# Gated cross-attention in split float32: the first batch's gate weights placed later and multiplied from halves, and eps as a column of the residual buffer

### Which function is being tuned?

```python
# x: (8, 512, 512) float32, memory: (8, 1601, 256), W_mem: (512, 256), W_gate: (512, 1024)
memory_proj = jnp.einsum('bme,de->bmd', memory, W_mem)
scores = jnp.einsum('bnd,bmd->bnm', hidden_states, memory_proj) / jnp.sqrt(jnp.float32(D))
attn = jax.nn.softmax(scores, axis=-1)
memory_context = jnp.einsum('bnm,bmd->bnd', attn, memory_proj)
gate_input = jnp.concatenate([hidden_states, memory_context], axis=-1)
gate = jax.nn.sigmoid(jnp.einsum('bnf,df->bnd', gate_input, W_gate) + b_gate)
fused = hidden_states + gate * memory_context
return _rmsnorm(fused, norm_w)     # fused * rsqrt(mean(fused**2) + 1e-6) * norm_w
```

### Which lines change?

The `WG2T` groups are transposed behind score tiles 7, 8, 9 and 10 (before 5, 7, 9, 11), and are now split into halves like the others, into eight of the ten slices of `p_lo` (2 to 9), which hold nothing else at that time. The V products are made of three fp32r matmuls for each k, and the first is in two parts, k = 0 and 1 ahead of the spreading of the maximum and k = 2 and 3 behind it. As `x_raw` no longer holds the transposed W_gate2, the load of the second batch's x waits for `pe_xt` only. `fused` has a 513th column that holds sqrt(eps * D), so that the sum of squares contains eps; it stands behind the buffers that TensorE reads. GpSimd's addition of eps is gone everywhere. In the tail tile 2 is scaled by VectorE (`output(B - 1, 2)`), where before GpSimd multiplied by `norm_rows` and ScalarE by the root.

```diff
-        fused = sb("fused", [P, NT, D])
-        squares_out = sb("squares_out", [P, D])
...
         ident = sb("ident", [P, P])
+        fused = sb("fused", [P, NT, D + 1])
+        squares_out = sb("squares_out", [P, D + 1])
         ones = sb("ones", [P, 1])
...
+        wg2t_hi, wg2t_lo = p_lo[:, 2 : 2 + DT, :], p_lo[:, 2 + DT : 2 + 2 * DT, :]
-        wg_raw = [
-            (gate, fused)[i // 2][:, 2 * (i % 2) : 2 * (i % 2) + 2, :].rearrange("p a f -> p (a f)")
-            for i in range(DT)
-        ]
+        wg_raw = [(gate, fused)[i // 2][:, 2 * (i % 2) : 2 * (i % 2) + 2, 0:D] for i in range(DT)]
...
-        WG2T_AT = [5, 7, 9, 11]
+        WG2T_AT = [7, 8, 9, 10]
...
 sync:
-            sp.wait_ge(pe_wt, V[-1] + 1)
+            sp.wait_ge(pe_xt, DT)
             load_x(1)
...
-                if j % 2 == 0:
-                    sp.wait_ge(tail_done, j // 2 + 1)
-                else:
-                    sp.wait_ge(out_done, NT * (B - 1) + j // 2 + 1)
+                if j == 0:
+                    sp.wait_ge(tail_done, 1)
+                else:
+                    sp.wait_ge(out_done, NT * (B - 1) + j)
...
 tensor, weights(g, ks=range(DT)):
-                        pe.wait_ge(wt_split_hi, WG2T[0] + 1)
+                        pe.wait_ge(wt_split_lo, WG2T[0] + 1)
...
-                    for k in range(DT):
-                        last = nc.tensor.matmul(dst[:, :], w_raw[:, k, c * P : (c + 1) * P], x_raw[:, k, :],
-                                                start=(k == 0), stop=(k == DT - 1))
+                    cs = slice(c * P, (c + 1) * P)
+                    for k in ks:
+                        last = product(dst[:, :], [(w_hi[:, k, cs], w_lo[:, k, cs], wg2t_hi[:, k, :], wg2t_lo[:, k, :])],
+                                       start=(k == 0), stop=(k == DT - 1))
...
-                    pe.wait_ge(wt_split_hi, WG2T[-1] + 1)
+                    pe.wait_ge(wt_split_lo, WG2T[-1] + 1)
                     for g in WG1T:
                         weights(g)
                     transpose_max(b)
-                    weights(V[0])
+                    weights(V[0], range(0, 2))
                     spread_max(b, first)
+                    weights(V[0], range(2, DT))
                     weights(V[1])

-                    pe.wait_ge(wt_split_lo, len(WT) + len(WG1T))
+                    pe.wait_ge(wt_split_lo, len(WT) + len(WG2T) + len(WG1T))
...
 scalar:
-                nc.scalar.activation(squares_out[:, :], fused[:, j, :], ACT.Square, scale=float(D) ** -0.5,
+                nc.scalar.activation(squares_out[:, :], fused[:, j, 0 : D + 1], ACT.Square, scale=float(D) ** -0.5,
                                      accum_out=sq_sum[:, j : j + 1]).then_inc(squares_done, 1)
...
-                    for g in [*WG1T, V[0]]:
+                    for g in WG1T:
                         weights(g)
...
-                        if t == 1:
-                            weights(V[1])
+                        if t < len(V):
+                            weights(V[t])
...
-            act.wait_ge(normed_by_pool, 1)
-            scale_by_root(2)
...
 vector (weights(g) also splits WG2T; V[0] and V[1] as on scalar):
+                    for t in (2 * p, 2 * p + 1):
+                        if first and t in WG2T_AT:
+                            weights(WG2T[WG2T_AT.index(t)])
...
             add_x(B - 1, 3)
+            dve.wait_ge(root_done, B + 2)
+            output(B - 1, 2)
             scale_by_norm(3)
...
 gpsimd, root(b) and tail_root(j) alike:
-                nc.gpsimd.tensor_tensor(mean_sq[:, :], sq_sum[:, :], eps_cols[:, :], ALU.add).then_inc(mean_done, 1)
-
-                pool.wait_ge(mean_done, b + 1)
-                nc.gpsimd.tensor_tensor(r_rms[:, :], mean_sq[:, :], minus_half[:, :], ALU.pow).then_inc(root_done, 1)
+                nc.gpsimd.tensor_tensor(r_rms[:, :], sq_sum[:, :], minus_half[:, :], ALU.pow).then_inc(root_done, 1)
...
-            nc.gpsimd.memset(eps_cols[:, :], EPS).then_inc(ready_half, 1)
+            nc.gpsimd.memset(fused[:, :, D : D + 1], math.sqrt(EPS * D)).then_inc(ready_half, 1)
...
-            pool.wait_ge(fused_done, NT * (B - 1) + 3)
-            nc.gpsimd.tensor_tensor(gate[:, 2, :], fused[:, 2, :], norm_rows[:, :], ALU.mult).then_inc(normed_by_pool, 1)
             tail_root(2)
             tail_root(3)
```

More of the change, by code:

```diff
@@ L26 @@
+import math
 from contextlib import ExitStack
@@ L122, in xattn_kernel @@
         sq_sum = sb("sq_sum", [P, NT])
-        mean_sq = sb("mean_sq", [P, NT])
         r_rms = sb("r_rms", [P, NT])
         minus_half = sb("minus_half", [P, NT])
-        eps_cols = sb("eps_cols", [P, NT])
+        wg2t_hi, wg2t_lo = p_lo[:, 2 : 2 + DT, :], p_lo[:, 2 + DT : 2 + 2 * DT, :]
         w_raw = x_again[:, :, :].rearrange("p a (k c) -> p (a k) c", c=C)
-        wg_raw = [
-            (gate, fused)[i // 2][:, 2 * (i % 2) : 2 * (i % 2) + 2, :].rearrange("p a f -> p (a f)")
-            for i in range(DT)
-        ]
+        wg_raw = [(gate, fused)[i // 2][:, 2 * (i % 2) : 2 * (i % 2) + 2, 0:D] for i in range(DT)]
         bank = [ctx.enter_context(nc.psum_tensor(f"bank{i}", [P, 512], F32)) for i in range(8)]
@@ L198, in xattn_kernel @@
         z_done, gated, fused_done = sem("z_done"), sem("gated"), sem("fused_done")
-        mean_done, root_done, out_done = sem("mean_done"), sem("root_done"), sem("out_done")
+        root_done, out_done = sem("root_done"), sem("out_done")
         ready_half = sem("ready_half")
-        normed, normed_by_pool, tail_done = sem("normed"), sem("normed_by_pool"), sem("tail_done")
+        normed, tail_done = sem("normed"), sem("tail_done")
         p_added = sem("p_added")
@@ L303, in store @@
                 sp.wait_ge(out_done, NT * b + j + 1)
-                sp.dma_start(out[b, j * P : (j + 1) * P, :], fused[:, j, :]).then_inc(fused_free[j], 16)
+                sp.dma_start(out[b, j * P : (j + 1) * P, :], fused[:, j, 0:D]).then_inc(fused_free[j], 16)
             def iteration(b, last):
@@ L343, in _ @@
             for i in range(DT):
-                sp.dma_start(wg_raw[i], wg[i * P : (i + 1) * P, :]).then_inc(in_wg, 16)
+                sp.dma_start(wg_raw[i], wg[i * P : (i + 1) * P, :].rearrange("p (a f) -> p a f", a=2)).then_inc(in_wg, 16)
             sp.dma_start(bias_rows[:, :], b_gate.partition_broadcast(P)).then_inc(in_rows, 16)
@@ L369, in _ @@
             for j in range(NT):
-                if j % 2 == 0:
-                    sp.wait_ge(tail_done, j // 2 + 1)
-                else:
-                    sp.wait_ge(out_done, NT * (B - 1) + j // 2 + 1)
-                sp.dma_start(out[B - 1, j * P : (j + 1) * P, :], fused[:, j, :]).then_inc(fused_free[j], 16)
+                if j == 0:
+                    sp.wait_ge(tail_done, 1)
+                else:
+                    sp.wait_ge(out_done, NT * (B - 1) + j)
+                sp.dma_start(out[B - 1, j * P : (j + 1) * P, :], fused[:, j, 0:D]).then_inc(fused_free[j], 16)
             for j in range(NT):
@@ L592, in weighted, with weights @@
                     last.then_inc(pe_u, 1)
-            def weights(g):
+            def weights(g, ks=range(DT)):
                 if g in WG2T and g > WG2T[0]:
@@ L619, in weights @@
                             half, k = (0, g - WG1T[0]) if g in WG1T else (1, g - WG2T[0])
-                            src = tile_columns(wg_raw[i][:, half * D : (half + 1) * D], k, DT)
+                            src = tile_columns(wg_raw[i][:, half, :], k, DT)
                         last = nc.tensor.transpose(to, src, ident[:, :])
-                last.then_inc(pe_wt, 1)
+                if ks[-1] == DT - 1:
+                    last.then_inc(pe_wt, 1)
             def iteration(b, first, last):
@@ L652, in iteration @@
                 if first:
-                    pe.wait_ge(wt_split_lo, len(WT) + len(WG1T) + len(V))
+                    pe.wait_ge(wt_split_lo, V[-1] + 1)
                 else:
@@ L787, in scale_by_root @@
                 act.wait_ge(root_done, B + j)
-                nc.scalar.activation(fused[:, j, :], gate[:, j, :], ACT.Copy,
+                nc.scalar.activation(fused[:, j, 0:D], gate[:, j, :], ACT.Copy,
                                      scale=r_rms[:, j : j + 1]).then_inc(tail_done, 1)
@@ L820, in weights @@
                 elif g in WG2T:
-                    dst = x_raw[:, g - WG2T[0], :]
+                    dst = wg2t_hi[:, g - WG2T[0], :]
                 elif g in WT:
@@ L1048, in transpose_next @@
                         if first:
-                            dve.wait_ge(wt_split_lo, 8)
+                            dve.wait_ge(wt_split_lo, V[-1] + 1)
                         else:
@@ L1066, in gate_ctx @@
                 dve.wait_ge(fused_free[j], 16 * (b + 1))
-                nc.vector.scalar_tensor_tensor(fused[:, j, :], gate[:, j, :], 1.0, ctx_bank(j, tail)[:, :],
+                nc.vector.scalar_tensor_tensor(fused[:, j, 0:D], gate[:, j, :], 1.0, ctx_bank(j, tail)[:, :],
```

(16 more changed lines are left out.)

### What did one profiled run look like?

One profiled execution on the slowest core, in us unless ns is written; L12 is line 12 of the kernel. 1 busy time (PEld: TensorE's weight loads), 2 busy tenths in 40 slices (PEclk: granted clock), 3 DMA queues, 4 the chain that ended last, 5 costly groups with the idle time before them and its releaser, 6 DMA issues.

```text
span 544.0 us, 8854 instructions
## 1 busy us (share of the span) xinstructions
PE 533.3 (98%) x2420; PEld 436.6 (80%) x2420; DVE 480.4 (88%) x758; ACT 315.9 (58%) x601; POOL 148.0 (27%) x127
## 2 busy tenths in 40 slices
PE   8899999999999999999999999999999999999994
PEld 7776888888888888888888888888888888888883
DVE  3779958899799997999978998989979999789967
ACT  4575636566465664666465763656556575557523
POOL 0005610065002540036200660015400263004703
PEclk9999999999999999999999999999999999999999
DMA  9855363621576207841278214762068510301033
GB/s 225 262 118 92 96 107 88 113 59 41 141 159 104 93 7 170 175 107 39 85 127 171 76 39 125 161 114 72 25 159 169 120 49 30 125 30 40 1 117 116
DMA packets 185861, 56.37 MB, mean 104 GB/s; under 512 B 161756, under 2 KB 175592, under 8 KB 185844
## 3 DMA queue, kind: packets, MB, share of 16 engines
q1 hardware_dynamic: 185316, 55.64, 43.7%
q10 hardware_dynamic: 528, 0.52, 0.3%
HBM read 46.15 MB, written 8.39 MB: 100 GB/s over the span
## 4 chain that ended last, share of the span: by engine, by line
PE 93%; SPq 3%; DMA 2%; DVE 1%; issue 0%; ACTq 0%; POOLq 0%; POOL 0%; DVEq 0%; ACT 0%
PE bank L387 21%; PE bank L389 21%; PE bank L388 21%; PE bank L586 8%; PE bank L587 8%; PE bank L588 8%; DMA fused<-in_L_xattn_W_gate_dram 2%; SPq L262 2%; PE bank L607 1%; PE bank L489 1%; PE bank L621 1%; PE bank L462 1%; PE bank L474 1%; PE bank L570 1%; DMA x_again<-in_x_dram 1%; PE bank L569 1%
## 5 line engine op out<-in xcount | busy, mean ns | idle before, releaser
L1229 POOL TENSOR_TENSOR psum_rows<-psum_rows,p_tmp 128x512 f32<-128x512 f32 (+1 forms) x88 | 122.9, 1397 | 71.6 <-ACT p_tmp L755 70.0
L919 DVE TENSOR_TENSOR p_lo<-p_tmp,p_hi 128x512 fp32r<-128x512 f32 (+1 forms) x104 | 92.6, 891 | 5.5 <-ACT p_hi L716 5.4
L1229 POOL TENSOR_TENSOR psum_rows<-p_tmp 128x512 f32<-128x512 f32 x8 | 10.4, 1297 | 275.2 <-ACT p_tmp L755 275.2
L755 ACT ACTIVATE p_tmp<-s 128x512 f32<-128x512 f32 (+1 forms) x104 | 64.5, 626 | 30.5 <-DVE s L960 29.3
L387 PE MATMUL bank<-q_hi,mt_hi 128*128 128x512 f32 (+1 forms) x208 | 81.9, 394 | 0.0
L389 PE MATMUL bank<-q_hi,mt_lo 128*128 128x512 f32 (+1 forms) x208 | 81.3, 391 | 0.0
L388 PE MATMUL bank<-q_lo,mt_hi 128*128 128x512 f32 (+1 forms) x208 | 81.2, 390 | 0.0
L586 PE MATMUL bank<-p_hi,mem_hi 128*128 128x512 f32 (+1 forms) x196 | 76.4, 390 | 0.0
L587 PE MATMUL bank<-p_lo,mem_hi 128*128 128x512 f32 (+1 forms) x196 | 76.4, 390 | 0.0
L588 PE MATMUL bank<-p_hi,mem_lo 128*128 128x512 f32 (+1 forms) x196 | 76.3, 390 | 0.0
L716 ACT ACTIVATE s<-bank 128x512 f32<-128x512 f32 (+1 forms) x104 | 62.0, 596 | 19.5 <-PE bank L389 19.1
(11 more groups left out here) (98 smaller groups left out, 1031.0 us busy)
## 6 DMA issues: line engine op xcount, KB each, us to landing
mem_raw<-in_ctx_dram SPq DMA_DIRECT2D x48, 256.0 KB, 3.1
mem_blocks<-in_ctx_dram SPq DMA_DIRECT2D x64, 136.0 KB
x_again<-in_x_dram SPq DMA_DIRECT2D x32, 256.0 KB, 2.7
out_dram<-fused SPq DMA_DIRECT2D x32, 256.0 KB, 2.1
x_raw<-in_x_dram SPq DMA_DIRECT2D x112, 64.0 KB, 2.0
mem_blocks<-in_ctx_dram SPq DMA_DIRECT2D x56, 64.0 KB, 2.0
x_raw<-in_x_dram SPq DMA_DIRECT2D x4, 256.0 KB, 5.1
gate<-in_L_xattn_W_gate_dram SPq DMA_DIRECT2D x2, 512.0 KB, 5.6
```

Of the source, the lines that this page charges most:

```text
L755: nc.scalar.activation(p_tmp[0:r, t % TMP_RING, :], s[0:r, t, :], ACT.Exp, scale=float(D) ** -0.5).then_inc(exp_done, 1)
L919: return nc.vector.tensor_tensor(dst, src, hi.bitcast(F32), ALU.subtract)
L1229: nc.gpsimd.tensor_tensor(psum_rows[0:r, :], a, p_tmp[0:r, t % TMP_RING, :], ALU.add).then_inc(p_added, 1)
```

### What were the times without the change?

| | |
|---|---|
| median of 3 runs | 545.03 us |
| the profiled execution's own time | 546.02 us |
| its span in the profile | 544.0 us |
| TensorE (PE) busy | 533.3 us, 98% |
| VectorE (DVE) busy | 480.4 us, 88% |
| ScalarE (ACT) busy | 315.9 us, 58% |
| GpSimd (POOL) busy | 148.0 us, 27% |
| granted TensorE clock, mean | 0.998 of full speed |
| chain that ended last | PE 93%, DMA issues 3%, DMA 2%, DVE 1% |

### What did the forecast say?

TensorE was taken to bound the kernel almost everywhere (busy 98% of the span); -1.4 - 1.3 + 0.3 - 1.0 - 0.3 = -3.7 us gave 541.3 us, between 540.0 and 543.3.

### Faster or slower?

The edit hardly moved the run time (-0.45%).

The changed kernel takes 542.93 us (median of 8 runs, 542.81 to 543.42); the kernel before, run beside it, 545.28 us (median of 8 with the three above, 544.39 to 547.01). The ratio is 0.9955, 95% interval 0.9942 to 0.9968, about 2.4 us less. The spread of the changed kernel is 0.6 us, that of the kernel before 2.6 us.

What follows compares the result with a forecast made beforehand.

Steps and rivals of the forecast that it cites:

- wait for W_gate gone: First batch: two more score tiles come ahead of the first gate-weight transposes, so TensorE's 1.39 us wait vanishes, -1.4 us.
- V products from halves, less the new wait: First batch: both V products as twelve products from halves, -1.3 us; VectorE's four more splits make TensorE wait, +0.3 us.
- tail: Behind TensorE's last product: tile 3's gating starts 1.0 us earlier without GpSimd's multiplication; removing the eps addition gives -0.26 us.
- The new waiting: First batch: VectorE's four more splits (2.47 us) delay the maximum and bias sums that TensorE needs, +0.3 us allowed.
- GpSimd's multiplication: Tail: multiplying by norm_rows (1.27 us) overlaps VectorE's output of tile 1; without it tile 3's gating starts about 1.0 us earlier.
- the addition of eps: Tail: GpSimd's addition, from 540.07 to the power at 540.33, goes away, -0.26 us.
- The output of tile 2 fits beside the last root: Tail: VectorE's added output of tile 2 fits beside the last root; no time was added for it.
- The way to the other side: VectorE's 2.47 us of splits make TensorE wait for all it saves, and the longer residual-row pitch slows the tail: 545.5 us.

### Why was the prediction right in direction and range, and its value 1.6 us too low?

Predicted were 541.3 us within 540.0 to 543.3, faster with 0.88; measured 542.93. The mechanisms that it named were at work; three of its terms were mis-sized, and one step in the tail failed. Of the 1.6 us, 0.25 is the kernel before itself, whose median the prediction took as 545.03 us and which came to 545.28.

**Where the time went.** The 2.4 us of the medians are about the sum of three parts, all outside the loop over the middle batches: TensorE's wait for W_gate that went, less TensorE work in the two V products, and a shorter tail. The stretch from the first weighted product to TensorE's last is the same, 474.84 and 474.80 us.

| part | forecast | measured |
|---|---|---|
| wait for W_gate gone | -1.4 | -0.8 to -1.05 (typical time); -1.5 in the profiled execution |
| V products from halves, less the new wait | -1.3 + 0.3 | -0.6 |
| tail | -1.3 | -1.0 |
| sum | -3.7 | -2.4 to -2.65 from the parts; -2.4 from the medians |

**The wait for W_gate: right cause, size read from one execution.** The prediction took the 1.39 us that TensorE stood for W_gate in the trace of before and removed all of it. The kernel before with nothing but the W_gate2 transposes moved behind later score tiles took 544.69 us, against 545.74 for the kernel before beside it (ratio 0.9985, 0.9975 to 0.9995, or 0.8 us), and its runs lay within 0.45 us where those of the kernel before lay within 2.3. With the first group alone put back behind tile 5 in the changed kernel the wait came back as 0.99 us in an execution of 544.08 us, while the fastest run took 542.90, the changed kernel's time. So the wait differs from execution to execution: the traces show 1.39 and 0.99 us, and the spread of 2.3 us lets one expect from about nothing to 2 us or more. The profiled execution, at 546.02 us, was 0.74 us slower than the median of before. The prediction had both numbers, 546.02 and 545.03, and did not ask which term held the difference. (The twelve products of 0.23 us that it put ahead of the wait are 2.8 us, not 2.7; both are more than the wait.)

**The V products: size right, the price of the splits wrong.** The forecast of 1.3 us less TensorE work holds: in the chain two products of 3.44 us (with 0.44 us for spreading the maximum, 7.3 us) became two of 2.8 us (5.95 us). What trace rows call eight matmuls are four products, each in two records of 0.43 us; one plain float32 product thus costs 0.86 us and its three fp32r products 0.68. The Trainium skill, page "FP8 and Floating Point Precision", section "TensorE Precision Notes", has a true FP32 matmul at four passes through the array; the trace agrees, 0.86 us being 3.8 steps of 0.227 us. The new waiting, allowed for with 0.3 us, was 0.70 us. It came at another place than the prediction named: neither at the maximum nor at the bias sums, but where the W_gate1 transposes wait for the last split of W_gate2. VectorE's order puts that split behind the running maximum of tile 11, and this waits for ScalarE. With the wait moved behind these transposes the time was 542.46 us, and the first batch 0.61 us shorter, so nearly all of the wait was given away by its place. With the V products put back as before it was 543.50 us: about 0.6 us is what they are worth as built (0.57 by the medians, 0.56 in the first batch of the two traces).

**The tail: sum nearly right, its two terms mis-sized against each other.** The prediction gave 1.0 us to GpSimd's multiplication and 0.26 us to the addition of eps. With the multiplication put back and eps left in the column, the gating of tile 3 started 4.90 us after TensorE's last product, against 5.34 before and 4.31 after: the multiplication is worth 0.59 us, and the remaining 0.44 us, by the rows, eps: GpSimd's addition for tile 1 took 0.60 us beside VectorE, and without it the root of tile 1 was there 0.27 us earlier, and with it the multiplication that held VectorE up. At the end of the tail the removed addition bought nothing (6.23 us before, 6.22 after), because VectorE's new output of tile 2 pushes its multiplication for tile 3 (536.63 to 537.31 us) onto GpSimd's last power: that power takes 0.83 us, and 0.54 us in the run where VectorE was idle beside it, whose end was 0.20 us shorter. "The output of tile 2 fits beside the last root" is the step that failed: this output ran ahead of the last root, while ScalarE took the squares, and the operation behind it collided with the root. In all four powers of the changed tail the power ends 0.40 or 0.41 us after the VectorE operation that it met, and in the four other traces with this tail the same four powers take the same 0.83, 0.96, 0.88 and 0.83 us. The Trainium skill, page "SBUF — State Buffer", section "Who interferes with whom", states that a DVE instruction with two SBUF inputs contends with a GpSimd instruction that reads SBUF, and that the order of issue, not the shape of the operation, decides who blocks. The trace agrees in both directions: the power (started 0.26 us behind VectorE's multiplication) is held up, and VectorE's output of tile 1 (started 0.19 us behind GpSimd's multiplication in the run with it) takes 1.45 us instead of 0.74.

**The way to the other side** was that VectorE's splits or the longer pitch of the residual rows eat the gain. The splits ate 0.7 us of the 1.35. The pitch costs VectorE nothing that can be seen (0.75 us for the addition of x in both traces), but it would have eaten everything without the buffer's new place, by a way that the prediction did not see: with the residual buffer at its old place the kernel took 546.23 us, 3.3 us more.

What stays open: why W_gate lands at different times from execution to execution; what besides this wait differs, as the kernel before had executions of 544.08 and 544.13 us, faster than any of the 11 with only the transposes moved (544.51 at least); and the exact share of each part in the median, as the kernel before varies by more than the parts. A wait for x at the very start, 0 to 0.9 us by trace, moves the first score between 15.66 and 16.11 us and is one such difference.

### What carries over to other kernels?

A wait on a DMA early in a kernel is a sample: compare the profiled execution's own time with the median, and price the wait by the median. When an engine is given one more operation that another waits for, as VectorE was with the low halves of W_gate2, look at what stands ahead of it in that engine's order and let the consumer's wait stand at the first instruction that really needs it; that was worth 0.5 to 0.6 us here. Count a small GpSimd operation by what VectorE runs beside it, and after a change look at which VectorE operation has moved onto it.

### What did the runs show of the hardware?

- TensorE's products took longer when their operands were shifted in the on-chip memory. With the residual buffer in front, the buffers behind it begin 64 bytes later in each partition than in the kernel before, if each buffer starts at the next multiple of 32 bytes, as the kernel itself reckons for its first one (8,208 and 2,052 bytes, rounded up to 8,224 and 2,080, instead of 8,192 and 2,048). The shifted operands' products step at 0.2335 instead of 0.2265 us (stationary operand) and 0.2289 instead of 0.2266 us (moving), and the kernel took 546.23 us instead of 542.93. Counted from the first buffer, all of TensorE's large operands begin at multiples of 128 bytes before and after the change, and the shifted ones do not. That this is what matters was not tried; only this one shift was. It does not explain everything either: the products of the weighted sum, whose buffers lie in front and do not move, step at 0.2273 instead of 0.2266 us.
- A GpSimd power of 128x1 took 0.54 us with VectorE idle, 0.54 to 0.56 us beside a VectorE operation that reads one large operand from the on-chip memory and one from TensorE's banks, and 0.83 to 0.98 us beside one that reads two from the on-chip memory.
